# An embedding tower on one core: the wide look-up moved from block 1 to block 0, the one-hot work of block 0 placed anew, and the first look-ups summed in three banks

## What was changed

The wide group is number 5 in the order of fields and is looked up for block 0, woven into its rounds 3 to 12; in block 1 it is gathered. Its tables are loaded ahead of the dense weights and split before round 0. The look-ups of block 1 lie in rounds 14 to 48 of block 0 in bites of two or three units, where they lay in rounds 3 to 17 in bites of up to nine; ScalarE makes 7 of 8 of their chunks (before 4) and VectorE one. The look-ups of groups 1 and 2 for block 0 are summed in the two banks of the ring's last slot.

```diff
-WIDE_GROUP = HOT_GROUPS
+WIDE_GROUP = 5
 WIDE_TABLE_ROWS = 1250
 WIDE_CHUNKS = 10
-WIDE_BLOCKS = (1,)
+WIDE_BLOCKS = (0,)
 HOT_P = HOT_TABLE_ROWS // CHUNKS
 PARTS = 3
 SMALL = HOT + WIDE
-ORDER = SMALL + tuple(f for f in range(FIELDS) if f not in SMALL)
+LARGE = tuple(f for f in range(FIELDS) if f not in SMALL)
+BEFORE_WIDE = GROUP * (WIDE_GROUP - HOT_GROUPS)
+ORDER = HOT + LARGE[:BEFORE_WIDE] + WIDE + LARGE[BEFORE_WIDE:]
 COLD_GROUPS = GROUPS - HOT_GROUPS
...
-def act_chunks(b, k):
-
-    if b == 1:
-        return 4
-    return 8 if k == WIDE_GROUP else 6
-
-
-def spread_out(k, first, sizes):
+def table_no(k):
+    return HOT_GROUPS if k == WIDE_GROUP else k
+
+
+def act_made(b, k):
+    if k == WIDE_GROUP:
+        return (1, 3, 5, 6, 8, 9)
+    return () if b == 0 else tuple(range(7 if b == 1 else 6))
+
+
...
-BITES_FIRST = {**spread_out(0, 3, (3, 3, 3, 3, 6, 6)), **spread_out(1, 9, (3, 3, 3, 6, 9)),
-               **spread_out(2, 14, (3, 6, 6, 9)), **spread_out(WIDE_GROUP, 18, (3, 6, 3, 6, 6, 6))}
-BITES_LATER = {**spread_out(0, 7, (2, 2, 2, 2, 3, 2, 2, 2, 2, 3, 2)), **spread_out(1, 32, (2, 2, 3, 2, 3, 2, 3, 2, 3, 2)),
-               **spread_out(2, 42, (2, 2, 3, 2, 3, 2, 3, 2, 3, 2))}
-SQUARES_AHEAD = at_rounds(2, 0, (47, 49, 51))
-SQUARES_FIRST = (at_rounds(1, 0, (0, 1, 2, 3)) + at_rounds(1, 1, (4, 6, 8, 9)) + at_rounds(1, 2, (10, 11, 13, 14)) +
-                 at_rounds(1, WIDE_GROUP, (15, 16, 17, 18)) + SQUARES_AHEAD)
-SQUARES_LATER = (at_rounds(1, 0, (6, 8, 10), 3) + at_rounds(1, 1, (12, 14, 16, 23, 25, 27)) +
-                 at_rounds(1, 2, (35, 37, 39, 41, 43, 45)) + SQUARES_AHEAD)
-EQUALS_FIRST = (at_rounds(1, 0, (1, 2, 3, 5), 4) + at_rounds(1, 1, (8, 9, 10, 11), 4) +
-                at_rounds(1, 2, (13, 13, 14, 15), 4) + at_rounds(1, WIDE_GROUP, (16, 17, 18, 18, 20, 21), 4))
-EQUALS_LATER = at_rounds(1, 0, (8, 10), 6) + at_rounds(1, 1, (18, 20), 6) + at_rounds(1, 2, (42, 44), 6)
-TURNS_FIRST = {0: 3, 6: 4, 11: 5, 17: 6, 23: 7, 32: 8, 41: 9}
+def at_rounds(ahead, k, places, made):
+    return [(i, (ahead, k, c)) for i, c in zip(places, made, strict=True)]
+
+
+BITES_FIRST = {**spread_out(0, WIDE_GROUP, 3, (3,) * 10), **spread_out(1, 0, 14, (2, 2, 2, 2, 3, 2, 2, 2, 2, 3, 2)),
+               **spread_out(1, 1, 26, (2, 2, 2, 2, 3, 2, 2, 2, 2, 3, 2)),
+               **spread_out(1, 2, 38, (2, 2, 2, 2, 3, 2, 2, 2, 2, 3, 2))}
+BITES_LATER = {**spread_out(1, 0, 7, (2, 2, 2, 2, 3, 2, 2, 2, 2, 3, 2)),
+               **spread_out(1, 1, 32, (2, 2, 3, 2, 3, 2, 3, 2, 3, 2)),
+               **spread_out(1, 2, 42, (2, 2, 3, 2, 3, 2, 3, 2, 3, 2))}
+SQUARES_AHEAD = at_rounds(2, 0, (47, 49, 51), (0, 1, 2))
+SQUARES_FIRST = (at_rounds(0, WIDE_GROUP, (0, 1, 3, 4, 6, 8), act_made(0, WIDE_GROUP)) +
+                 at_rounds(1, 0, (10, 11, 13, 14, 16, 17, 19), act_made(1, 0)) +
+                 at_rounds(1, 1, (20, 22, 23, 25, 27, 28, 30), act_made(1, 1)) +
+                 at_rounds(1, 2, (31, 33, 34, 36, 37, 38, 40), act_made(1, 2)) + SQUARES_AHEAD)
+SQUARES_LATER = (at_rounds(1, 0, (6, 8, 10), (3, 4, 5)) + at_rounds(1, 1, (12, 14, 16, 23, 25, 27), act_made(2, 1)) +
+                 at_rounds(1, 2, (35, 37, 39, 41, 43, 45), act_made(2, 2)) + SQUARES_AHEAD)
+EQUALS_FIRST = (at_rounds(0, WIDE_GROUP, (0, 1, 3, 5), (0, 2, 4, 7)) + at_rounds(1, 0, (15,), (7,)) +
+                at_rounds(1, 1, (27,), (7,)) + at_rounds(1, 2, (39,), (7,)))
+EQUALS_LATER = (at_rounds(1, 0, (8, 10), (6, 7)) + at_rounds(1, 1, (18, 20), (6, 7)) +
+                at_rounds(1, 2, (42, 44), (6, 7)))
+TURNS_FIRST = {0: 3, 6: 4, 13: 6, 21: 7, 31: 8, 40: 9}
 TURNS_LATER = {FIRST_ROUND[g] - 3: g for g in range(HOT_GROUPS, GROUPS)}
-WIDE_SPLIT_AFTER = {"high": 9, "rest": 11, "middle": 12, "low": 14}
+WIDE_LOW_AFTER = 0
...
-LATER_ROWS_AFTER = 1
+LATER_ROWS_AFTER = 8
...
-    order = [("hot", 0, k) for k in range(HOT_GROUPS)]
+    order = [("hot", 0, 0)]
...
+        def bank(b, k):
+
+            return t_ps[:, SLOTS - 1, k - 1, :] if b == 0 and k in (1, 2) else misc_ps[:, :]
...
             load_hot_tables(2)
+            load_hot_tables(WIDE_GROUP)
             load_dense(0)
             load_weights(1)
             load_hot_ids(HOT_GROUPS)
@@ -418,7 +432,6 @@
             load_dense(1)
             load_hot_ids(HOT_GROUPS + 1)
             load_weights(3)
-            load_hot_tables(WIDE_GROUP)
             load_dense(2)
             load_weights(4)
...
             act.wait_ge(vectors_in, 16)
+            split_high(WIDE_GROUP)
             evacuate_hot(0, 1)
             evacuate_hot(0, 2)
+            split_middle(WIDE_GROUP)
             for b in range(BLOCKS):
                 for i in range(NR):
                     if b and i == COPY_H_AFTER:
                         copy_h(b - 1)
-                    if b == 0 and i == WIDE_SPLIT_AFTER["high"]:
-                        split_high(WIDE_GROUP)
-                    if b == 0 and i == WIDE_SPLIT_AFTER["middle"]:
-                        split_middle(WIDE_GROUP)
-                    if i in bites(b) and bites(b)[i][2] == PARTS * chunks(bites(b)[i][0]):
-                        evacuate_hot(b + 1, bites(b)[i][0])
+                    if i in bites(b) and bites(b)[i][3] == PARTS * chunks(bites(b)[i][1]):
+                        evacuate_hot(*bites(b)[i][0:2])
                     if b and i in MLP_AFTER:
                         mlp(b - 1, MLP_AFTER[i])
...
             split_low(2)
             compare_first(2, 0, CHUNKS)
+            split_rest(WIDE_GROUP)
             for b in range(BLOCKS):
                 for i in range(NR):
                     multiply(b, i)
...
-                    if b == 0 and i == WIDE_SPLIT_AFTER["rest"]:
-                        split_rest(WIDE_GROUP)
-                    if b == 0 and i == WIDE_SPLIT_AFTER["low"]:
+                    if b == 0 and i == WIDE_LOW_AFTER:
...
-                    if q:
+                    pe.wait_ge(low_parts, table_no(k) + 1)
+                    if ("hot", b, k) in BEFORE_IN_MISC:
                         take_misc(("hot", b, k))
                 for unit in range(first, end):
                     c, part = divmod(unit, PARTS)
                     if part == 0:
-                        if b and c < act_chunks(b, k):
+                        if c in act_made(b, k):
                             pe.wait_ge(act_hot, act_hot_count(q, c))
                         else:
                             pe.wait_ge(dve_hot, dve_hot_count(q, c))
                     for f in range(GROUP):
-                        last = pe.matmul(misc_ps[f * E:(f + 1) * E, :], table_chunk(k, f, c, part),
+                        last = pe.matmul(bank(b, k)[f * E:(f + 1) * E, :], table_chunk(k, f, c, part),
                                          one_hot[0:HOT_P, (FIRST_CHUNK[q] + c) % CHUNKS, f, :], start=(unit == 0),
...
-                        look_up(b + 1, *bites(b)[i])
+                        look_up(*bites(b)[i])
...
```

More of the change, by code:

```diff
@@ L80, with spread_out @@
 DW_PIECES = (0, 3, 24, NR)
-DOUBLE = HOT_GROUPS + 1
+LN = BS // QUADS
 def chunks(k):
     return WIDE_CHUNKS if k == WIDE_GROUP else CHUNKS
-def act_chunks(b, k):
-    if b == 1:
-        return 4
-    return 8 if k == WIDE_GROUP else 6
-def spread_out(k, first, sizes):
+def table_no(k):
[4 more added lines that the diff above has]
+    return () if b == 0 else tuple(range(7 if b == 1 else 6))
+def spread_out(ahead, k, first, sizes):
     at, places = 0, {}
     for i, size in enumerate(sizes):
-        places[first + i] = (k, at, at + size)
+        places[first + i] = (ahead, k, at, at + size)
         at += size
@@ L106, in spread_out @@
     return places
-def at_rounds(ahead, k, places, first=0):
-    return [(i, (ahead, k, first + n)) for n, i in enumerate(places)]
-BITES_FIRST = {**spread_out(0, 3, (3, 3, 3, 3, 6, 6)), **spread_out(1, 9, (3, 3, 3, 6, 9)),
-               **spread_out(2, 14, (3, 6, 6, 9)), **spread_out(WIDE_GROUP, 18, (3, 6, 3, 6, 6, 6))}
-BITES_LATER = {**spread_out(0, 7, (2, 2, 2, 2, 3, 2, 2, 2, 2, 3, 2)), **spread_out(1, 32, (2, 2, 3, 2, 3, 2, 3, 2, 3, 2)),
-               **spread_out(2, 42, (2, 2, 3, 2, 3, 2, 3, 2, 3, 2))}
@@ L145, in bites @@
 def bites(b):
-    if b + 1 == BLOCKS:
-        return {}
     places = BITES_LATER if b else BITES_FIRST
-    return {i: bite for i, bite in places.items() if bite[0] != WIDE_GROUP or b + 1 in WIDE_BLOCKS}
-LOOKUPS = [(0, k) for k in range(HOT_GROUPS)] + [(b + 1, bites(b)[i][0]) for b in range(BLOCKS) for i in sorted(bites(b))
-                                                 if bites(b)[i][1] == 0]
+    return {i: (b + ahead, *bite) for i, (ahead, *bite) in places.items() if b + ahead < BLOCKS}
+LOOKUPS = [(0, k) for k in range(HOT_GROUPS)] + [bites(b)[i][0:2] for b in range(BLOCKS) for i in sorted(bites(b))
+                                                 if bites(b)[i][2] == 0]
 LOOKUP_NO = {what: q for q, what in enumerate(LOOKUPS)}
@@ L159 @@
 GATHER_NO = {what: n for n, what in enumerate(GATHERS)}
```

(46 more changed lines are left out.)

## What the kernel has to compute

```python
e = jnp.stack([tbl_0[ids[:, 0]], ..., tbl_39[ids[:, 39]]], axis=1)   # 2048 x 40 x 32
xi, xj = e[:, idx_i, :], e[:, idx_j, :]                              # 780 pairs
t = jnp.einsum('bpe,pef->bpf', xi, W)
p = jnp.einsum('bpf,bpf->bp', t, xj)
h = p @ dense_w + dense_b
mu = jnp.mean(h, axis=-1, keepdims=True)
var = jnp.mean(jnp.square(h - mu), axis=-1, keepdims=True)
z = (h - mu) * jax.lax.rsqrt(var + 1e-3) * gamma + beta
h = jnp.concatenate([z, dense_ctx], axis=1)
h = jnp.maximum(h @ W_top1 + b_top1, 0.0)
h = jnp.maximum(h @ W_top2 + b_top2, 0.0)
y = h @ W_top3
```

## Baseline

| what | value |
|---|---|
| time, median of 3 runs | 631.02 us (627.58 to 631.89) |
| the profiled execution: own time, span | 629.23 us, 627.3 us |
| granted TensorE clock, mean | 0.989 |
| TensorE busy | 602.8 us (96%) |
| VectorE busy | 556.5 us (89%) |
| ScalarE busy | 251.5 us (40%) |
| GpSimd busy | 417.1 us (66%) |
| products of VectorE (L636), 424 | 488.7 us, 1205 ns each |
| one-hot chunk on ScalarE (L483, L489), 52 of each | 1989 ns + 1910 ns |
| one-hot chunk on VectorE (L618), 54 | 765 ns each |
| gathers on GpSimd (L446), 432 | 416.4 us, 964 ns each |

### Profiler output for the unedited kernel

The page is one execution under the profiler, slowest core; times in us unless marked ns, Lnnn a source line. Parts: engine busy times, 40 slices in busy tenths (PEclk is TensorE's granted clock), DMA queues, the critical chain, the costliest instruction groups (busy, mean ns, idle before and its releaser), DMA issues.

```text
span 627.3 us, 11689 instructions
## 1 busy us (share of the span) xinstructions
PE 602.8 (96%) x5012; PEld 176.7 (28%) x5012; DVE 556.5 (89%) x530; ACT 251.5 (40%) x184; POOL 417.1 (66%) x437
## 2 busy tenths in 40 slices
PE   2899998999999999999999999999999999999978
PEld 0332332222322322222322223222322223222222
DVE  4968998899999999889999999889989998789971
ACT  4468897420002954534951955526700101000002
POOL 6777777777777777777777777777777777710000
PEclk9989999999999999999999999999999999999997
DMA  5598031200000110200110010000000000000000
GB/s 136 115 260 209 15 67 27 48 13 15 14 15 14 40 22 15 47 15 14 42 21 15 21 43 13 15 14 16 14 15 14 15 13 14 15 4 1 1 0 1
DMA packets 24410, 22.06 MB, mean 35 GB/s; under 512 B 7820, under 2 KB 23388, under 8 KB 24360
## 3 DMA queue, kind: packets, MB, share of 16 engines
q1 hardware_dynamic: 9784, 13.63, 8.6%
q0 software_dynamic: 13824, 7.11, 6.7%
q10 hardware_dynamic: 752, 0.60, 0.4%
HBM read 21.23 MB, written 0.07 MB: 34 GB/s over the span
## 4 chain that ended last, share of the span: by engine, by line
PE 88%; ACT 5%; issue 3%; DVE 2%; DMA 1%; SPq 0%; DVEq 0%
PE t_ps L758 39%; PE h_ps L771 31%; PE misc_ps L741 10%; PE misc_ps L791 3%; ACT one_hot L483 3%; PE t_ps L791 1%; PE misc_ps L816 1%; ACT one_hot L489 1%; DMA products<-in_tbl 1%; PE misc_ps L801 1%; DVE products L636 1%; PE t_ps L836 0%; PE misc_ps L786 0%; DVE products L603 0%; ACT wide_parts L459 0%
## 5 line engine op out<-in xcount | busy, mean ns | idle before, releaser
L636 DVE TENSOR_TENSOR products<-t_ps,windows 128x1024 f32<-128x1024 f32 (+1 forms) x424 | 488.7, 1205 | 43.6 <-PE t_ps L758 41.0
L446 POOL DMA_INDIRECT x_rows<-in_cold_rows,ids_sb x432 | 416.4, 964 | 131.6 <-issue 130.7
L758 PE MATMUL t_ps<-windows,w_sb 32*128 32x512 f32 x1680 | 289.6, 643 | 3.5 <-DVE products L636 2.2
L771 PE MATMUL h_ps<-products,dw_sb 128*16 128x512 f32 x1680 | 223.5, 600 | 0.0
L758 PEld LDWEIGHTS t_ps<-windows,w_sb 32*128 32x128 f32 x1680 | 96.2, 184 | 150.8 <-issue 90.1
L483 ACT ACTIVATE one_hot<-hot_ids_h,vectors_sb 125x2048 bf16<-125x2048 f16 x52 | 103.4, 1989 | 8.6 <-PE misc_ps L741 8.5
L489 ACT ACTIVATE one_hot<-one_hot 125x2048 bf16<-125x2048 bf16 x52 | 99.3, 1910 | 1.5
L741 PE MATMUL misc_ps<-one_hot,hot_parts 125*32 125x512 bf16 x1152 | 81.6, 391 | 6.1 <-DVE hot_parts L608 3.9
L771 PEld LDWEIGHTS h_ps<-products,dw_sb 128*16 128x16 f32 x1680 | 27.9, 94 | 162.1 <-issue 99.1
L741 PEld LDWEIGHTS misc_ps<-one_hot,hot_parts 125*32 125x32 bf16 x1152 | 34.4, 100 | 70.9 <-issue 51.3
L502 ACT ACTIVATE h_sb<-h_ps,vectors_sb 128x512 f32<-128x512 f32 x4 | 2.7, 687 | 118.4 <-PE h_ps L771 118.4
(11 more groups left out here) (42 smaller groups left out, 81.7 us busy)
## 6 DMA issues: line engine op xcount, KB each, us to landing
x_rows<-in_cold_rows,ids_sb POOLq DMA_INDIRECT x432, 2.3
hot_ids_h<-hot_ids_dram SPq DMA_DIRECT2D x10, 512.0 KB
products<-in_tbl SPq DMA_DIRECT2D x12, 125.0 KB
w_sb<-in_w_rows SPq DMA_DIRECT2D x1, 960.0 KB
dw_sb<-in_dw SPq DMA_DIRECT2D x4, 228.0 KB
w_sb<-in_w_rows SPq DMA_DIRECT2D x1, 896.0 KB, 13.1
w_sb<-in_w_rows SPq DMA_DIRECT2D x1, 704.0 KB, 9.7
dw_sb<-in_dw SPq DMA_DIRECT2D x4, 168.0 KB
```

The source lines that it names most:

```text
L446: pool.indirect_dma_start(x_rows[:, g - HOT_GROUPS, t, :], None, cold_rows[:, :], bass.IndirectOffsetOnAxis(ap=rows_sb[:, b, g - HOT_GROUP ...
L636: dve.tensor_tensor(products[:, m % RING, at, :], t_ps[:, m % SLOTS, at, :], factor, ALU.mult).then_inc(multiplied, 1)
L758: last = pe.matmul(t_ps[:, m % SLOTS, s % 2, :], w_sb[s * E:(s + 1) * E, i * P:(i + 1) * P], window(b, ROUNDS[i][s][0])[s * E:(s + 1) * E, ...
L771: last = pe.matmul(h_ps[QUAD * s:QUAD * s + D, :], dw_sb[:, UNITS_BEFORE[i] + at, :], products[:, m % RING, s % 2, :], start=(i == 0), sto ...
```

## A guess before measuring

TensorE was taken to bound block 0's rounds with woven look-ups, VectorE those without. Spreading gains 7.6 us and the banks 2.2, less at most 0.7 for a transpose and 0.5 for frictions: 622.5 us, range 617 to 628.

## Measured

Run time went down by 1.4%.

| | before | after |
|---|---|---|
| median | 630.27 us (4 runs) | 620.81 us (4 runs, 620.13 to 622.71) |
| ratio | 1 | 0.9859 (95% interval 0.9827 to 0.989) |
| profiled execution: own time, span | 629.23, 627.3 us | 620.49, 618.5 us |
| mean granted clock | 0.989 | 0.989 |
| VectorE busy | 556.5 us | 549.7 us |

The kernel is 1.4% faster, 8.9 us by the ratio.

The account below looks back on a forecast made before the run.

Parts of the forecast that it names:

- Rounds 0 to 2: Start of block 0: these rounds stay near 10 us after the change.
- an allowance of 1.2 us for a transpose and for frictions: Set against the gain: at most 0.7 us for block 1's added transpose and 0.5 us for frictions.
- The look-up rounds: Block 0: TensorE bounds rounds with woven look-ups; spreading 102 units takes 147.9 us to 140.3, a gain of 7.6.
- Rounds 3 to 52 of the changed kernel, added up from TensorE's costs: Block 0: rounds 3 to 12 27.5 us, round 13 3.3, 33 look-up rounds 84.5, six bare 14, turns 1.
- The fear that ScalarE keeps up only narrowly: ScalarE must make 27 chunks by round 41 of block 0 at 3.9 us each, 105 us, barely in time.
- The three banks: Ahead of round 0: they remove two waits for copies out of one bank, 1.39 and 0.80 us, gaining 2.2 us.
- GpSimd isn't on the path: GpSimd gathers 27 groups as before, block 0 spared one where block 1 was, and doesn't set the time.
- The strongest way to the other side: Ahead of round 0: wide tables land late, chunks come late, losing the 9 us and 3 more, 634 us; slower 0.05.
- Block 1's extra transpose: Block 1 takes over one transpose, which costs at most 0.7 us.

## Afterwards

### Why the prediction's time was right and its split was not

The forecast was 622.5 us, and 620.81 was measured. Two causes stand behind the 1.4%, about half and half. The first is the three banks for the look-ups ahead of round 0: put alone into the kernel before, they took 4.0 us off by the medians (ratio 0.9919), and taken out of the changed kernel they cost 4.7 us. The other half lies in rounds 3 to 52 of block 0, which took 138.1 us before and 130.8 after: VectorE had less to do there, 121.6 us of work instead of 131.0. Rounds 0 to 2 gave 1.6 us of this back. About 2.4 us are shown directly, by nine comparisons put back on VectorE; the rest is a reading of the table below.

The misses of the forecast partly cancelled. It gave block 0 a gain of 7.6 us, where 5.65 were measured, and the banks 2.2, where the first products came 3.35 us earlier; of an allowance of 1.2 us for a transpose and for frictions, 0.2 us show behind block 0. That the time came within 2 us is in part luck.

**The look-up rounds: the gain 2 us too large, its cause wrong.** The prediction said that TensorE bounds the woven rounds, since up to nine look-up units crowd into one, and that spreading the same 102 units makes block 0 faster by 7.6 us. But spreading alone gave nothing: the kernel before with its units spread took 632.45 us, 0.4% slower, and with 15 of GpSimd's gathers left out as well it came to a ratio of 0.9992. The step that failed is the pricing of evenly woven rounds by TensorE alone. With VectorE's comparisons as before, the 50 spread rounds took 138.66 us, 2.77 each, where 2.56 were forecast for a round with look-up units. The stretch from round 3 to round 52 follows VectorE's work until TensorE's comes near it:

| kernel | VectorE busy, rounds 3 to 52 | length |
|---|---|---|
| units spread, comparisons as before, gathers shortened | 132.4 us | 138.7 us |
| before (units crowded) | 131.0 | 138.1 |
| changed, nine comparisons back on VectorE | 126.9 | 133.3 |
| changed | 121.6 | 130.8 |

Only the last two rows differ in one thing, nine comparisons made by VectorE or by ScalarE. The third differs from the first also in where the wide group is looked up and split and in the banks (the banks alone left this stretch at 138.1 us), so that its shorter length comes from VectorE's work is inferred. From the first row to the third, 5.5 us less work go with a stretch shorter by 5.4; from the third to the last, 5.3 us less work shorten it by 2.4 only. TensorE's own work in these 50 rounds is an estimated 50 x (1.07 + 0.98) + 34 x 0.65 = 124.6 us, from its durations at full clock for interaction, contraction and three look-up units. That is less than VectorE's work in the first three rows and more than it in the last. What left VectorE in block 0 is 11 of 18 one-hot comparisons of about 0.7 us and one transpose, and the two subtractions that split the wide tables (1.48 us each) left rounds 3 to 52. The prediction knew that the comparisons move to ScalarE and priced ScalarE's load, but left VectorE's relief out of the sum.

What spreading is for is then a matter of ScalarE. In the kernel before, the chain of waits runs through ScalarE from 64.9 to 106.7 us, where it makes one-hot chunks one after the other (busy for 41.6 us of these 41.9):

```profile
64.87 0.02 ACT windows L496
64.90 0.47 issue
65.37 1.99 ACT one_hot L483
...
104.78 1.92 ACT one_hot L489
106.70 0.04 issue
106.75 0.83 PE misc_ps L741 x12
```

TensorE waited only 1.4 us for these chunks and was busy for 39.6 of the 41.9 us, so both engines were nearly full in the crowded rounds. ScalarE had no room there for VectorE's comparisons: seven chunks of a look-up at 3.9 us each are 27 us. That spreading made that room is argued; crowded units with few comparisons on VectorE were not tried.

**Rounds 3 to 52 of the changed kernel, added up from TensorE's costs: right.** Rounds 3 to 13 were forecast at 30.8 us and took 30.89. For rounds 14 to 52, 99.5 us were forecast (33 rounds at 2.56, six without look-up units, transposes), and 99.95 measured. The pace of 2.56 was taken from a later block that already ran this pattern, and it held because VectorE's work had shrunk: with nine comparisons back on VectorE the same rounds took 102.4 us. The fear that ScalarE keeps up only narrowly did not come true: from round 3 to round 52 TensorE never waited for one of its one-hot chunks.

**Rounds 0 to 2: missed.** They were to stay near 10 us and took 11.8. The last split of the wide tables, a transpose and a comparison, 1.48 + 0.70 + 0.79 us, now lie between the products of rounds 0 and 1, and TensorE waits 2.73 us for them:

```profile
41.19 2.07 PE L768 MATMUL t_ps<-windows,w_sb 32*128 32x512 f32 x4 [2.73 <-DVE products L647]
```

With the split moved one round on, those rounds took 10.4 us, and the kernel was no faster (621.23 us).

**The three banks: right in kind, too small.** The prediction took the two waits of one trace, 1.39 and 0.80 us, for their worth. Put alone into the kernel before, the banks bring the first products 3.16 us earlier and shorten rounds 0 to 2 by 0.82 us, where TensorE's clock was low for a shorter time (a mean of 0.82 instead of 0.67). The 3.16 us are more than the two waits because the first wait has no fixed size. Its end is set by ScalarE, which copies the bank only after a table split that waits for VectorE: at 24.5 to 24.9 us in seven of eight traces, although the look-up before it ended anywhere from 21.7 to 23.2 us. With the banks, a look-up that ends early lets the next one start early, here 0.8 us earlier. By the Trainium skill, "PSUM — Partial Sum Buffer", section "Engine vs sequencer instructions", ScalarE's queue is strictly first in, first out; the trace agrees, with a finished bank left standing until 24.85 us behind the split at 23.89.

**"GpSimd isn't on the path": true of the changed kernel only.** With the units spread but the wide group still looked up for block 1, block 0 gathers seven groups, and the rows of the fifth landed at about 108.8 us, when TensorE had been idle for 2.2 us; leaving 15 gathers out took that wait away and gave back about 3 us. Looking the wide group up for block 0, as its sixth group, takes one group's 20 us out of that row, and in the changed kernel nothing waits for gathered rows in block 0. So the move keeps the gathers ahead of the quicker rounds.

**The strongest way to the other side** (wide tables late, 634 us) did not come: they were split on ScalarE at 26.7 us, ahead of the second copy, and that copy started at 28.2 us, when its look-up ended.

**Block 1's extra transpose**, at most 0.7 us by the prediction, is not seen apart: all that follows block 0 changed by 0.2 us.

### What to carry to other kernels

Before pricing a stretch by one engine, add up the work of every engine that it will hold after the change: with 132 us of work on VectorE the evenly woven rounds took 139 us, although TensorE's own work there is an estimated 125. A wait for a copy ends when the copying engine's queue comes to it, so price it by what stands ahead in that queue, and not by the idle time of one trace. When rounds get quicker, look at every stream with a fixed rate of its own (here 20 us of gathers a group) for the moment at which it is caught up with.

### What the runs showed of the hardware

TensorE's granted clock falls to its lower level for some 3 to 10 us within the first 52 us of all eight traces. It is 0.50 or 1.00 where it doesn't change within a stretch, which are 1.2 and 2.4 GHz. In the kernel before it fell between 40 and 42 us, although TensorE had stood still for only 0.57 us ahead of it. In the changed kernel it fell during TensorE's wait of 2.73 us:

```profile
38.00:40.00 2.00, 0.46 (x4) 0.00 (x0) 2.00 (x4) 2.00 (x2) 1.70 (x2) 0.78 1.11 243
40.00:42.00 2.00, 0.81 (x2) 0.51 (x4) 2.00 (x3) 1.97 (x2) 1.70 (x2) 0.50 1.05 362
...
44.00:46.00 2.00, 2.00 (x12) 0.52 (x8) 1.18 (x2) 1.97 (x2) 1.65 (x2) 0.51 0.97 202
46.00:48.00 2.00, 2.00 (x28) 0.48 (x20) 1.25 (x2) 2.00 (x2) 1.39 (x3) 1.00 1.14 240
```

By the Trainium skill, "TensorE: Matmul & The Clock Gate", Part 1, the clock gate passes either half of the clock or all of it, 1.2 or 2.4 GHz. These rows agree, with 0.78 and 0.51 only where the clock changed within the stretch. With the three banks alone the low stretch was shorter (0.82 as the mean of rounds 0 to 2, against 0.67 in the kernel before). With the units spread alone it came at 24 to 28 us instead, behind the idle time of 2.65 us before the second look-up. Over 36 runs of the kernel before, those with a mean clock of 0.997 had a median of 626.7 us (7 runs), those with 0.989 a median of 629.1 (10), those with 0.986 one of 631.1 (12). The clock and the time go together here; that is 4.4 us between identical programs, as much as either half of the change is worth, so a difference of this size needs either many runs or runs of the same mean clock. At 0.989 the changed kernel had 621.1 us: 8.0 us less than the kernel before at that clock.
